# Selector and bias passes of L0 with 128 rows of weights in place of 64

**Profiler page.** One profiled execution on the slowest core, in us unless ns is written; L12 is line 12 of the kernel. 1 busy time (PEld: TensorE's weight loads), 2 busy tenths in 40 slices (PEclk: granted clock), 3 DMA queues, 4 the chain that ended last, 5 costly groups with the idle time before them and its releaser, 6 DMA issues.

```text
span 1278.3 us, 17034 instructions
## 1 busy us (share of the span) xinstructions
PE 1062.9 (83%) x4796; PEld 785.6 (61%) x4796; DVE 903.4 (71%) x2728; ACT 614.6 (48%) x1199; POOL 639.9 (50%) x583
## 2 busy tenths in 40 slices
PE   4999999978889999999765479999278863999990
PEld 3777777646666777777544267777156652777770
DVE  6888877868887887887544357777469863677774
ACT  4445444444444445444311046766256630666663
POOL 2555555533324555555457715655404675356661
PEclk9999999989998999999855579999689985999995
DMA  9940000000000000000001357674410114676736
GB/s 318 417 191 1 0 0 0 1 0 1 1 1 1 1 1 0 0 0 0 1 33 49 115 198 245 217 246 156 123 34 20 37 43 141 217 244 208 245 115 212
DMA packets 44855, 122.47 MB, mean 96 GB/s; under 512 B 8240, under 2 KB 21168, under 8 KB 38896
## 3 DMA queue, kind: packets, MB, share of 16 engines
q1 hardware_dynamic: 34800, 100.92, 22.2%
q0 software_dynamic: 9984, 20.73, 5.2%
HBM read 30.92 MB, written 42.27 MB: 57 GB/s over the span
## 4 chain that ended last, share of the span: by engine, by line
PE 35%; DVE 12%; POOL 11%; DMA 8%; issue 7%; ACT 6%; DVEq 0%; POOLq 0%; ACTq 0%; SPq 0%
PE bank L775 8%; PE bank L776 7%; PE bank L777 7%; DMA y_rows<-ysb,to_row 6%; POOL slot_rows L489 6%; POOL y_rows L509 5%; PE bank L781 3%; PE bank L838 2%; DVE lo L1756 1%; PE bank L1021 1%; ACT work L653 1%; DVE xn L1217 1%; DMA y_pairs<-y_rows 1%; DVE work L1464 1%; PE bank L1116 1%
## 5 line engine op out<-in xcount | busy, mean ns | idle before, releaser
L454 POOL TENSOR_TENSOR lo<-work,hi 128x512 fp32r<-128x512 f32 (+1 forms) x176 | 226.1, 1284 | 234.3 <-ACT hi L584 234.2
L509 POOL DMA_INDIRECT y_rows<-ysb,to_row x184 | 186.4, 1013 | 162.1 <-DVE ysb L1725 118.2
L584 ACT ACTIVATE hi<-work 128x512 fp32r<-128x512 f32 (+1 forms) x176 | 111.1, 631 | 115.5 <-DVE work L1415 115.2
L775 PE MATMUL bank<-xh,w_high 128*128 128x512 f32 (+1 forms) x352 | 155.8, 443 | 1.7 <-ACT work L590 1.5
L489 POOL DMA_INDIRECT slot_rows<-row,pos x128 | 125.1, 977 | 60.3 <-issue 34.6
L590 ACT ACTIVATE work<-bank 128x512 f32<-128x512 f32 (+1 forms) x176 | 102.7, 593 | 107.3 <-PE bank L777 107.3
L1400 DVE TENSOR_TENSOR work<-work,bank 128x512 f32<-128x512 f32 (+1 forms) x176 | 120.1, 683 | 47.1 <-ACT work L590 38.8
L1756 DVE TENSOR_TENSOR lo<-work,hi 128x512 fp32r<-128x512 f32 x184 | 126.8, 691 | 21.8 <-ACT hi L655 18.1
L776 PE MATMUL bank<-xl,w_high 128*128 128x512 f32 (+1 forms) x352 | 140.0, 398 | 0.0
L777 PE MATMUL bank<-xh,w_low 128*128 128x512 f32 (+1 forms) x352 | 140.0, 398 | 0.0
L653 ACT ACTIVATE work<-bank,staged 128x512 f32<-128x512 f32 x184 | 129.6, 705 | 8.4 <-PE bank L777 8.1
(11 more groups left out here) (220 smaller groups left out, 2367.3 us busy)
## 6 DMA issues: line engine op xcount, KB each, us to landing
staged<-experts SPq DMA_DIRECT2D x46, 1028.0 KB, 5.0
slot_rows<-row SPq DMA_DIRECT2D x1, 19008.0 KB, 51.5
xg<-slot_rows SPq DMA_DIRECT2D x46, 264.0 KB, 4.0
y_pairs<-y_rows SPq DMA_DIRECT2D x16, 512.0 KB, 5.1
experts_raw<-w_all SPq DMA_DIRECT2D x2, 2048.0 KB, 14.0
y_rows<-ysb,to_row POOLq DMA_INDIRECT x184, 2.4
w_raw<-w_all SPq DMA_DIRECT2D x4, 520.0 KB, 7.4
slot_rows<-row,pos POOLq DMA_INDIRECT x128, 2.3
```

Of the source, the lines that this page charges most:

```text
L454: nc.gpsimd.tensor_tensor(lo[0:M, n, :], work[0:M, 1, n, :], hi[0:M, n, :].bitcast(F32), ALU.subtract).then_inc(s_ul, 1)
L509: nc.gpsimd.indirect_dma_start(y_rows[:], bass.IndirectOffsetOnAxis(to_row[:, t % 4, b:b + 1], 0), ysb[:, t % 2, b, :], None).then_inc(m_s ...
L584: A(hi[0:M, n, :], work[0:M, 1, n, :], ACT.Copy).then_inc(s_uh, 1)
L775: MM(dst, w_hi, x_hi, start=start, stop=False)
```

**Timings so far.**

| what | value |
|---|---|
| median of 3 runs | 1278.23 us (1277.23 to 1283.66) |
| profiled execution | 1280.07 us, its span 1278.3 us, granted clock 0.902 |
| TensorE matmul, busy | 1062.9 us (83%) |
| TensorE weight load, busy | 785.6 us (61%) |
| VectorE, busy | 903.4 us (71%) |
| ScalarE, busy | 614.6 us (48%) |
| GpSimd, busy | 639.9 us (50%) |
| DMA in the first two of 40 slices | 318 and 417 GB/s |

**Task.**

```python
def _L0_ffn_ref(...):
    shared = silu(x @ shared_w_gate.T) * (x @ shared_w_up.T) @ shared_w_down.T
    shared = shared * sigmoid(x @ shared_gate_w.T)
    probs = softmax(x @ gate_w.T)
    rw, sel = top_k(probs, 2)
    rw = rw / rw.sum(axis=-1, keepdims=True)
    combine = zeros((N, 16)).at[arange(N)[:, None], sel].set(rw)
    gu = einsum('nd,edf->nef', x, w_gate_up)
    g, h = split(gu, 2, axis=-1)
    h = silu(g) * h
    return einsum('nef,efd,ne->nd', h, w_down, combine) + shared

def _L0_attn_ref(...):
    query, keys, values = h @ Wq + bq, h @ Wk + bk, h @ Wv + bv
    query_weight = softmax((query @ Wqa + bqa) * inv_sqrt_d, axis=-1)
    pooled_query = cumsum(query_weight * query, axis=1) / scaling
    mixed_keys = pooled_query * keys
    keys_weight = softmax((mixed_keys @ Wka + bka) * inv_sqrt_d, axis=-1)
    pooled_keys = cumsum(keys_weight * mixed_keys, axis=1) / scaling
    return pooled_keys * values

x = x + 0.5 * L0_ffn(layernorm(x))
x = x + L0_attn(layernorm(x))
x = x + 0.5 * L0_ffn(layernorm(x))
x = x + 0.5 * L1_ffn(layernorm(x))
x = x + L1_attn(layernorm(x))
x = x + 0.5 * L1_ffn(layernorm(x))
```

**Change tried.** The tiles `brow`, `sel_raw`, `sel` and `combT` get 128 partitions in place of 64. The selector matrix comes from memory with 128 rows, of which the lower 64 are zero. The transposed routing weights and the bias rows are copied on all 128 partitions. Both matmuls then contract over 128 rows. No instruction is added or taken away.

```diff
-        brow = sb("brow", [64, 3, D], F32R)
+        brow = sb("brow", [P, 3, D], F32R)
...
-        with nc.sbuf_tensor("sel_raw", [64, PAIRS + 2, P], F32) as sel_raw:
+        with nc.sbuf_tensor("sel_raw", [P, PAIRS + 2, P], F32) as sel_raw:
             pass
-        sel = sb("sel", [64, PAIRS + 2, P], F32R)
+        sel = sb("sel", [P, PAIRS + 2, P], F32R)
...
-        combT = sb("combT", [64, 2, GTOK], F32R)
+        combT = sb("combT", [P, 2, GTOK], F32R)
...
             def take_comb(s, r, m, p):
                 act.wait_ge(s["combT"], r + 1)
-                A(combT[:, p, :], RB[0:64, :], ACT.Copy).then_inc(s_ct, 1)
+                A(combT[:, p, :], RB[:], ACT.Copy).then_inc(s_ct, 1)
...
-            A(brow[:].rearrange("p b d -> p (b d)"), small0[0:64, B_ROWS:B_ROWS + 3 * D], ACT.Copy).then_inc(s_bhi, 1)
+            A(brow[:].rearrange("p b d -> p (b d)"), small0[:, B_ROWS:B_ROWS + 3 * D], ACT.Copy).then_inc(s_bhi, 1)
...
                 if bias is not None:
-                    row = brow[:, bias, :].unsqueeze(1).broadcast_to([64, TILES, D])
+                    row = brow[:, bias, :].unsqueeze(1).broadcast_to([P, TILES, D])
                     MM(dst[:], sel[:, PAIRS + 1, :], row, start=True, stop=False)
...
-            low = brow[LO:, :, :].rearrange("p b d -> p (b d)")
+            low = brow[LO:64, :, :].rearrange("p b d -> p (b d)")
             V.tensor_tensor(low, small0[LO:64, B_ROWS:B_ROWS + 3 * D], low.bitcast(F32), ALU.subtract).then_inc(s_blo, 1)
...
-    sel0 = np.zeros((64, PAIRS + 2, P), np.float32)
+    sel0 = np.zeros((P, PAIRS + 2, P), np.float32)
```

**Estimate beforehand.** TensorE was taken to bound L0's expert layers, busy 33.00 of 33.00 us with hidden stalls. From 1278 us, less 45 for selector passes, less 3 for bias passes, plus 1 for loading, gave 1231 us, range 1216 to 1252.

**Outcome.** Faster: a run takes 2.6% less time than it did.

The changed kernel takes 1244.22 us (median of 4 runs, 1244.08 to 1248.80) against 1278.05 us before (4 runs): 33.8 us less, ratio 0.9735 with a 95% interval of 0.9699 to 0.977. The profiled execution took 1244.18 us, its span is 1242.4 us against 1278.3, the mean granted clock 0.897 against 0.902.

A forecast was written before the change was run, and what follows sets the result against it.

The forecast's parts named there:

- The cause of the gain: L0 expert layers, TensorE: each 64-row selector pass costs about 0.40 us too much, its weight load unhidden; 128 rows remove it.
- The size of the removed stall: Selector passes of L0's expert layers: up to 144 x 0.40 = 58 us removed from TensorE.
- The share that VectorE takes back: L0 expert layers: VectorE at some 90% of a shortened group, its routing work bunched, so 45 of 58 us gained.
- The bias passes: L0 attention: 24 passes, at most 10 us to gain; TensorE waits for VectorE there too, so 3 us taken.
- The price: Kernel start: loading 320 KB more of selectors takes under 1 us, booked as 1 us.

**Why the gain was there, and smaller than forecast.**

**The cause of the gain: right, and measured.** The forecast said that a selector pass with 64 rows of weights costs 0.40 us too much among passes with 96 or 128 rows, and that 128 rows remove it. With 128 rows the start distances about it went from 0.33, 0.43 and 0.34 to 0.23 each. With each 64-row pass issued twice in a row the kernel took 33.4 us more, 0.23 us a pass, so the added pass paid nothing for its height. The cost lies in the change of height between neighbours, 0.20 us each way. That is the main cause of the 33.8 us, and it lies in the selector passes alone: with the 24 bias passes left at 64 rows the kernel took 1243.25 us, against 1244.22 with both.

The forecast also named how: the weight load is not hidden behind the running matmul. The trace bears this out. Weight loads, kernel before (start us, length us; the matmuls on them start at 210.15, 210.48 and 210.91 us):

```profile
209.92 0.19 PEld L777 LDWEIGHTS bank<-hi,w_low 96*128 96x128 f32 x1
210.48 0.18 PEld L838 LDWEIGHTS bank<-combT,sel 64*128 64x128 f32 x1 [0.37 <-issue]
210.91 0.19 PEld L775 LDWEIGHTS bank<-xh,w_high 128*128 128x128 f32 x1 [0.25 <-issue]
```

and kernel after (matmuls at 226.29 and 226.52 us):

```profile
226.06 0.19 PEld L838 LDWEIGHTS bank<-combT,sel 128*128 128x128 f32 x1
226.29 0.19 PEld L775 LDWEIGHTS bank<-xh,w_high 128*128 128x128 f32 x1
```

With equal heights a load starts 0.23 us ahead of its matmul, beside the one before. Going into the 64-row form and coming out of it, the load starts only with its own matmul. Where two 64-row passes stood side by side, the load of the second again started 0.23 us ahead.

The Trainium skill, TensorEngine Tiling (Array Packing), "Key Properties", says that changing the tiling mode drains the engine; its "Available Configurations" list row tiling with 64 rows apart from no row tiling with 128. The trace agrees that a change costs time, 0.20 us; it does not show a mode itself. The shared expert's passes with 96 rows start 0.23 us apart like the 128-row ones. TensorE: Matmul & The Clock Gate, "Why this matters for your kernels", also of the Trainium skill, gives a single matmul with 32 rows the time of one with 128. No run here has 32 rows; with 64 rows between higher ones the trace shows 0.40 us more, so for such a neighbourhood the measurement decides.

**The size of the removed stall: nearly right.** Forecast 144 x 0.40 = 58 us; the distances about the 144 passes shrank by 55.6 us, 0.39 a pass. Behind transposes or routing logits, the start after the selector pass still comes 0.32 us later with 128 rows; 0.39 us was saved behind the transposes and 0.29 us behind the logits.

**The share that VectorE takes back: the step that was mis-sized.** The forecast gave 13 of 58 us to new waits on VectorE and so booked 45. It worked this out for a group of about 33 us; a group took 30.53 us, 33 us being the length of the stretch that was read, but VectorE's share, some 90%, comes out the same for either. From the first matmul to the last the changed kernel is 35.6 us shorter; 55.6 were removed, so 20.0 came back, 18.9 of them in the two expert layers. Where the forecast booked 45, 36.7 us were left (55.6 less 18.9). Of the 18.9, 14.6 us stand in front of the transposes of the two expert layers, where TensorE before had no wait at all from 56 to 220 us. Two checks tie these to VectorE. With its product of gate and up done on 256 of 512 columns, the kernel before kept its group of 30.53 us, and so TensorE alone set that pace. The changed kernel with the same cut took 1227.65 us, 16.6 us less, 12.6 of them in the two expert layers, and its groups fell from 28.5 to 27.5 us. The reason that a share of busy time did not show the size: VectorE's 28.69 of 33 us is not full, but its instructions stand in a fixed order, and two of its results are wanted in the middle of TensorE's order. The wait for the next group's input, kernel after, VectorE (start us, length us):

```profile
198.59 0.69 DVE L1415 TENSOR_TENSOR work<-work,bank 128x512 f32<-128x512 f32 x1 [0.19 <-DVE work L1400]
199.20 0.68 DVE L1400 TENSOR_TENSOR work<-work,bank 128x512 f32<-128x512 f32 x1
200.34 2.06 DVE L1217 TENSOR_SCALAR xn<-x_sb,mv,rstd 128x128 f32 x4 [0.46 <-POOL rstd L435]
202.32 0.67 DVE L1415 TENSOR_TENSOR work<-work,bank 128x512 f32<-128x512 f32 x1
202.92 0.67 DVE L1333 TENSOR_TENSOR x_sb<-x_sb,bank 128x512 f32 x1
```

and TensorE at the same time:

```profile
202.78 0.39 PE L777 MATMUL bank<-hi,w_low 128*128 128x512 f32 x1
203.72 0.65 PE L781 MATMUL bank<-small_sb,xn 128*128 128x128 f32 x4 [0.56 <-DVE x_sb L1333]
204.13 0.48 PE L838 MATMUL bank<-combT,sel 128*128 128x512 f32 x1
```

VectorE waits 0.46 us for GpSimd's `rstd`, normalises for 2.06 us, multiplies by the routing weights (L1415), and then adds the previous group's output to `x_sb`, which frees the bank that the transposes want. TensorE stands 0.56 us. What part of this wait is the serial chain and what part VectorE's load was not tried apart.

**The bias passes: wrong.** The forecast took 3 us for them. The L0 attention took 131.7 us against 130.9 before, and 131.0 with the bias passes at 64 rows. Against 64 rows their distances were 7.2 us shorter, and the distances to transposes that wait for VectorE's normalised input 6.8 us longer. The four steady periods of that stage, 13.2 to 13.7 us each, kept their length in all three kernels, so what was removed there was on an engine that does not bound them. A second part was not foreseen: a later period took 15.0 us in place of 12.7, with the granted clock at one half for 6.8 us of it, which took back the 0.6 us saved at each of three places at the ends of the stage. Over the whole stage the granted clock was 0.92, against 0.95 before and 0.94 with the bias passes at 64 rows. Whether the 128-row bias passes cause this fall is open; with the same bias passes and a lighter VectorE in the expert layers, this period stood at the full clock and took 12.5 us.

**The price: small.** The forecast took 1 us for 320 KB more of selectors. From the first matmul to the 9th selector pass the kernel is 2.0 us shorter, of which the selector passes saved 2.3; so the price is some 0.3 us at most.

**What to carry to other kernels.**

Read the distances between starts, not the busy share: an engine that is "busy" throughout two layers held 55.6 us of stall here, and the sign was one form of matmul whose neighbours start 0.33 and 0.43 us apart among 0.23. Where passes of one height of weights stand alone among passes of another, padding the weights and the data with zero rows cost TensorE nothing here: a 128-row pass starts 0.23 us apart like the others. Putting the odd ones next to each other should save too, since a pair of 64-row passes paid the 0.40 us once; such an order was not run. Before a saving on the engine that sets the pace is booked in full, list the places where its order waits for the next engine and how early that engine's result stands there now: 14.6 of 55.6 us came back at two such places.

**What the runs showed of the hardware.**

A change between 64 and 128 (or 96) rows of weights lengthens two start distances by 0.10 us each at the full clock, the one into the changed pass and the one behind it, and the weight load then starts with its own matmul and not 0.23 us ahead. A pass with 512 columns behind a run of short float32 matmuls (transposes, routing logits) has its successor 0.31 to 0.32 us later in place of 0.23 even with equal heights, and that stayed when the selectors got 128 rows. Whether the change of number format does this, or the short matmuls themselves, which start 0.11 us apart where a weight load takes 0.19, no run here parts.
